# Batch 6's q moved ahead of the first scores, negated maxima loaded between the stacks, MLP weights loaded and split earlier

## Chip, cores and metric

The kernel runs on one core of one Trainium2 chip. The metric is the device time of one execution in microseconds (us), the median of several runs of the same program.

## What is computed

Eight batches of 256 tokens with 256 features go through two layers. The first is a low-rank adapter whose weights are made for each batch from a condition vector. The second is a transformer block with conditioned layer norms, 16 heads of width 16, and an MLP of width 1024. Cut to what matters:

```python
dWd = ((h_lang @ Wdd.T + bdd) * 0.1).reshape(B, BN, D)
dWu = ((h_lang @ Wdu.T + bdu) * 0.1).reshape(B, D, BN)
down = relu(einsum('bld,bnd->bln', x, Wd + dWd) + bd)
x = x + einsum('bln,bdn->bld', down, Wu + dWu) + bu
# t, then cond = silu(t + c_embd) @ W_c.T + b_c, in six parts g1, b1, g2, b2, a1, a2
h = layernorm(x) * g1[:, None, :] + b1[:, None, :]
q, k, v = split(h @ W_qkv.T + b_qkv, 3)          # 16 heads of 16
attn = softmax(q @ k^T / 4)
x = x + ((attn @ v) @ W_o.T + b_o) * a1[:, None, :]
h = layernorm(x) * g2[:, None, :] + b2[:, None, :]
x = x + (gelu_tanh(h @ W_f1.T + b_f1) @ W_f2.T + b_f2) * a2[:, None, :]
```

## The kernel before

Most products are made in three passes of rounded operands: each float32 operand is cut into a high and a low part, and hi x hi, hi x lo and lo x hi are added up (`three`, lines 931 to 940). A high part is a copy by ScalarE (from PSUM with the bias, `q_high`, `k_high`, line 494; of weights, `weights_high`, line 529). A low part is the whole less the high part, by VectorE (`q_low`, `k_low`, line 716) or GpSimd (`low`, line 378).

The stages follow one another, but overlap:

- **Generated weights** (to about 50 us). 16 chunks of 1 MB come into a ring of 9 slots, and TensorE turns them into the adapters' weights. The slots are used again afterwards: slots 0 to 3 for the stacks, 4 and 5 for probabilities and q/k parts, 6 for `wf1_f` and later gelu's output, 7 for `xT`, `wf2_f` and gelu's high part.
- **Fronts** of batches 0 to 5 (to about 109 us). Each runs adapter, layer norm, transposes, q, k and v for a batch, in a loop `for b in range(FRONTS)` written out on each engine. Batches 6 and 7 have their q, k and v projected in the attention iterations 0 and 1, as filler between scores. From b = 2 on, row maxima of batch 0 are made in between (`early_max`).
- **Attention iterations** i = 0 to 7. In iteration i TensorE makes the transposed scores of batch i (`score_pair`, line 1115), two heads at a time, ScalarE their exponentials (line 638), TensorE the products with v (`values`, line 1133). Between them stand the scores of batch i + 1 for the row maxima (`max_pair`, line 1096, from n = LAG = 4 on; the maxima by VectorE, line 761), and parts of the MLP of batches i - 1 and i - 2 (`mlp_in`, `mlp_out`, through line 938). Behind the last scores: output projection, norm, the next part of the MLP.

The row maximum is subtracted inside the matmul: row 48 of a stack of q holds the negated maxima, and k's has ones. Three DMAs of each batch serve that. `save(b)` (line 254) writes q and k parts to DRAM. `stack(b, w, dst)` (line 262) reads them back in six DMAs, three parts for each of two row groups, in the layout of the stacks. `stack_negmax(b)` (line 269) loads the transposed negated maxima in two more. All DMAs are issued by SyncE, in the order of its program, into one queue. TensorE's order is written out by hand, and each engine waits on counting semaphores. TensorE waits for `stacked` ahead of the first `max_pair` of a batch, and for `m_stacked` ahead of its first scores.

Where the change touches it, SyncE's program was this: save(0) and the six and six of stack(0) behind wf1's load, then saves and the stack of batch 1, wf2's load between save(3) and save(4). In the iterations:

```python
                if i + 2 < B:
                    sp.wait_ge(st_done, 8 * (i + 1))
                    stack(i + 2, 0, q_stack)
                    stack(i + 2, 1, k_stack)
                if i + 1 < B:
                    stack_negmax(i + 1)
```

ScalarE takes wf1's high part in quarters at b = 1 to 4 of the fronts, and wf2's at n = 7, 9, 11, 13 of iteration 1; GpSimd takes the low part of each in one instruction over 128 x 2048, behind `base_of` in iterations 0 and 1. `relu(b + 3)` stands behind `copy_v(b)` on ScalarE, and TensorE's `up(b)` waits for it. `q_high(b)` writes into the buffer of batch b - 2, so for b = 2 to 5 it waits until save(b - 2) has landed.

Of the kernel before, what the change touches and what calls it, by code (L numbers as in the profile page):

```python
# [6 lines left out]
ALU = mybir.AluOpType  # L7
# [3 lines left out]
B = 8  # L11
P = 256
# [51 lines left out]
def build(nc, x_tok, x_feat, cols_in, hbd_in, ident_in, base_in, small_w, wc_in, wqkv_in, wf1_in, wdelta_in,  # L64
          wf2_in, wo_in, rows_in, bcrow_in, out):
    ctx = ExitStack()
    with ctx:
# [165 lines left out]
        def _(sp):  # L233
# [79 lines left out]
            sp.dma_start(wo_f[:, :], wo_in).then_inc(ld_wo, 16)  # L313
            sp.wait_ge(delta_done, NCHUNK)
            sp.dma_start(wf1_f[:, :], wf1_in).then_inc(ld_wf1, 16)

# [3 lines left out]
            stack(0, 0, q_stack)  # L320
            stack(0, 1, k_stack)
            save(1)
            save(2)
# [5 lines left out]
            save(3)  # L329
            sp.wait_ge(down_done, 4)  # L330
            sp.dma_start(wf2_f[:, :], wf2_in).then_inc(ld_wf2, 16)
            save(4)
# [6 lines left out]
            for i in range(B):  # L339
                if i == 1:  # L340
                    for p in range(2):
                        sp.wait_ge(qk_saved[p], 16 * (FRONTS // 2))
                    save(B - 1)
                if i == FRONTS - 2:
                    sp.wait_ge(qk_late_saved, 16 * 2)
                if i >= 2:
                    load_a12(i)
                    store(i - 2)
                if i + 2 < B:
                    sp.wait_ge(st_done, 8 * (i + 1))  # L350
                    stack(i + 2, 0, q_stack)
                    stack(i + 2, 1, k_stack)
                if i + 1 < B:
                    stack_negmax(i + 1)
                if i == 0:
                    save(B - 2)
# [6 lines left out]
        def _(pool):  # L363
# [25 lines left out]
            def weights_low(n, w, whole):  # L389
                pool.wait_ge(w_hi, n + 4)  # L390
                low(w[1][:, :, :].rearrange("p k n -> p (k n)"), whole[:, :],
                    w[0][:, :, :].rearrange("p k n -> p (k n)")).then_inc(w_lo, 1)

# [74 lines left out]
        def _(act):  # L468
# [140 lines left out]
            for b in range(FRONTS):  # L609
                if b == 0:  # L610
                    q_high(0)
                    k_high(0)
                h1T_high(b + 1)
                if b >= 1:
                    if b == FRONTS - 1:
                        copy_negmax(0)
                    q_high(b)
                    k_high(b)
                if 1 <= b <= 4:
                    weights_high(wf1, wf1_f, ld_wf1, b - 1, 4)  # L620
                copy_v(b)
                if b + 3 < B:
                    relu(b + 3)
                if b == 3:
                    act.wait_ge(a_saved, 16)
                    weights_high(wo, wo_f, ld_wo)

            for i in range(B):
                for n in range(NH):
# [14 lines left out]
                    if i == 0 and n == 3:  # L644
                        act.wait_ge(h1tr_done, B)
                        act.wait_ge(v_done, B - 2)
                        high_of(h1T[1][0], (B_H1, B_DN), B - 1, M_G1, M_B1, 2).then_inc(h1T_hi, 1)
                        q_high(B - 2, ACC)
                    if i == 0 and n == 8:
                        k_high(B - 2, ACC)  # L650
                    if i == 0 and n == 13:
                        copy_v(B - 2, ACC)
                    if i == 1 and n == 3:
                        copy_v(B - 1, ACC)
                    if i == 1 and n in (7, 9, 11, 13):
                        weights_high(wf2, wf2_f, ld_wf2, (n - 7) // 2, 4)
                copy_o(i, 1)
# [33 lines left out]
        def _(dve):  # L691
# [41 lines left out]
            def q_low(b, at_=B_Q):  # L733
                dve.wait_ge(q_hi, b + 1)
                low_part(parts(b)[:, 0, 1], parts(b)[:, 0, 0], at_, C_BQKV).then_inc(q_lo, 1)

            def k_low(b, at_=B_K):
# [118 lines left out]
            for b in range(FRONTS):  # L856
# [13 lines left out]
                if b == 0:  # L870
                    dve.wait_ge(pe_cond, 5)
                    modulation(4, M_BANKS[0])
                    dve.wait_ge(ld_wc2, 32)
                    dve.tensor_tensor(a_sb[:, :], PS[0:B, M_BANKS[1], :], a_sb[:, :], ALU.add).then_inc(dve_cond, 1)
            dve.wait_ge(h1tr_done, B)
            dve.wait_ge(h1T_lo, B - 1)
            whole_of(h1T_f, (B_H1, B_DN), B - 1, M_G1, M_B1, 2).then_inc(h1T_f_ready, 1)

            for i in range(B):
# [3 lines left out]
                for n in range(NH):  # L883
                    if i + 1 < B:
                        row_max(i + 1, n)
                    if i == 0 and n == 1:
                        q_low(B - 2, ACC)
                    if i == 0 and n == 5:
                        k_low(B - 2, ACC)
# [42 lines left out]
        def _(pe):  # L932
# [375 lines left out]
            for b in range(1, FRONTS):  # L1308
# [11 lines left out]
                early_max(b, 2)  # L1320

            pe.wait_ge(x1_ready, B)
            pe.wait_ge(q_lo, FRONTS)
            pe.wait_ge(k_lo, FRONTS)
            pe.wait_ge(v_ready, FRONTS)
            pe.wait_ge(negmaxT_ready, 1)
            for i in range(B):
# [5 lines left out]
                for n in range(0, NH, RT):  # L1333
# [8 lines left out]
                    if c >= 0 and n in (0, 2, 4, 8):  # L1342
                        mlp_out(c, (4, 5, 6, 6, 7)[n // 2])
                    if i == 0 and n in (0, 2):
                        project_q(B - 2, ACC, (n // 2,))
                    if i == 0 and n == 2:
                        h1_transpose(B - 1)
                    if i == 0 and n in (6, 8):
                        if n == 6:
                            pe.wait_ge(q_lo, B - 1)  # L1350
                        project_k(B - 2, ACC, (n // 8,))
                    if i == 0 and n in (10, 12):
# [131 lines left out]
```

## Time and profile before

| | us |
|---|---|
| median of 3 runs | 350.43 (348.76 to 350.51) |
| the profiled execution | 353.8 |
| its span, first to last instruction | 352.0 |
| TensorE matmuls busy | 315.5 (90%) |
| TensorE weight loads busy | 242.4 (69%) |
| VectorE busy | 208.5 (59%) |
| ScalarE busy | 208.6 (59%) |
| GpSimd busy | 105.2 (30%) |

The profile is of one execution. Engines are named PE (TensorE), PEld (its weight loads, which overlap the matmuls), ACT (ScalarE), DVE (VectorE), POOL (GpSimd) and SP (SyncE; SPq is its queue of DMA issues). L1115 is line 1115 of the kernel. Granted clock is the share of full speed that TensorE was given, 1.00 for 2.4 GHz and 0.50 for 1.2 GHz. A wait is put down to what ended it.

### The profile page before, as it was taken

How to read it: one execution, taken by the hardware profiler on the slowest of the kernel's cores; microseconds unless marked ns; L12 is line 12 of the kernel's file. 1: busy time of each engine (PE TensorE's matmuls, PEld its weight loads, DVE VectorE, ACT ScalarE, POOL GpSimd, SP SyncE). 2: the span in 40 equal slices, each digit the busy share in tenths (PEclk: the TensorE clock that was granted, in tenths of full speed). 3: DMA queues.
4: the chain of work that ended last, by engine and by line, in shares of the span. 5: the costliest groups of instructions: out<-in, count | busy, mean ns of one | idle time of the engine just before them, and what ended most of it. 6: DMA issues, size and time to landing. Idle time of an engine off the chain costs nothing.

```text
span 352.0 us, 6673 instructions
## 1 busy us (share of the span) xinstructions
PE 315.5 (90%) x2624; PEld 242.4 (69%) x2624; DVE 208.5 (59%) x416; ACT 208.6 (59%) x418; POOL 105.2 (30%) x92
## 2 busy tenths in 40 slices
PE   0698878998998898699999999999999999999996
PEld 0232238796887567456877977977977977966896
DVE  0031227766994566367767777767767777731743
ACT  0332024475655463457876876876876876886661
POOL 4000046643531800245034034034034044044130
PEclk9999999999998589659999999999999999999999
DMA  7999999889995019705706807806905801001000
GB/s 254 426 424 417 419 387 415 346 130 295 156 359 205 0 33 133 256 3 85 98 2 135 107 2 135 107 3 133 110 2 130 112 2 61 2 2 61 2 33 30
DMA packets 18623, 52.89 MB, mean 150 GB/s; under 512 B 2960, under 2 KB 5648, under 8 KB 15136
## 3 DMA queue, kind: packets, MB, share of 16 engines
q1 hardware_dynamic: 18592, 52.47, 54.7%
q8 instruction: 21, 0.34, 0.5%
q14 instruction: 10, 0.08, 0.1%
HBM read 41.82 MB, written 10.50 MB: 149 GB/s over the span
## 4 chain that ended last, share of the span: by engine, by line
PE 55%; DMA 19%; ACT 9%; DVE 6%; SPq 5%; issue 3%; POOL 3%; ACTq 0%; DVEq 0%; POOLq 0%
PE PS L938 24%; PE PS L1133 9%; DMA q_stack<-negmaxT 8%; PE PS L1115 7%; DMA ring<-wdelta_in 5%; PE PS L1096 4%; PE PS L1235 4%; SPq L262 3%; DMA k_stack<-qk_scr 2%; DMA base<-base_in 2%; ACT probs L638 2%; ACT h2T_hi L486 2%; DMA qk_scr<-qk_parts 2%; PE PS L976 1%; POOL wf_lo L378 1%
## 5 line engine op out<-in xcount | busy, mean ns | idle before, releaser
L761 DVE TENSOR_REDUCE negmax<-PS 128x2 f32<-128x512 f32 x128 | 82.4, 686 | 24.2 <-PE PS L1096 21.3
L638 ACT ACTIVATE probs<-PS 128x512 f32<-128x512 f32 x128 | 69.4, 597 | 39.8 <-PE PS L1115 39.2
L1115 PE MATMUL PS<-q_stack,k_stack 49*128 49x256 f32 x256 | 35.2, 357 | 8.2 <-DMA q_stack<-negmaxT 3.7
L366 POOL TENSOR_TENSOR rs<-ve,neghalf 128x2 f32<-128x2 f32 x16 | 13.4, 840 | 92.7 <-DVE ve L705 92.1
L938 PE MATMUL PS<-wf_hi,g_hi 128*128 128x256 f32 x128 | 38.8, 303 | 0.0
L938 PE MATMUL PS<-h2T_hi,wf_hi 128*128 128x256 f32 x124 | 38.5, 310 | 0.0
L1115 PEld LDWEIGHTS PS<-q_stack,k_stack 49*128 49x128 f32 x256 | 21.4, 206 | 23.2 <-ACT probs L638 10.9
L1133 PE MATMUL PS<-probs,v_all 128*32 128x256 f32 x512 | 37.2, 411 | 0.2 <-ACT probs L638 0.2
L1235 PE MATMUL PS<-ring,hbd 128*32 128x512 f32 x128 | 26.0, 692 | 11.9 <-DMA base<-base_in 10.8
L938 PE MATMUL PS<-wf_lo,g_hi 128*128 128x256 f32 x128 | 36.2, 283 | 0.0
L938 PE MATMUL PS<-wf_hi,g_lo 128*128 128x256 f32 x128 | 36.1, 282 | 0.0
L938 PE MATMUL PS<-h2T_lo,wf_hi 128*128 128x256 f32 x124 | 35.2, 284 | 0.0
L938 PE MATMUL PS<-h2T_hi,wf_lo 128*128 128x256 f32 x124 | 35.2, 284 | 0.0
L1096 PE MATMUL PS<-k_stack,q_stack 48*128 48x256 f32 x256 | 29.9, 314 | 2.7 <-DMA k_stack<-qk_scr 1.6
L1096 PEld LDWEIGHTS PS<-k_stack,q_stack 48*128 48x128 f32 x256 | 21.4, 204 | 11.6 <-DVE negmax L761 9.3
L559 ACT ACTIVATE gelu_f<-PS,cols 128x256 f32<-128x256 f32 x64 | 26.4, 465 | 3.5 <-PE PS L1189 3.0
L693 DVE TENSOR_TENSOR g_lo<-gelu_f,g_hi 128x512 fp32r<-128x512 f32 x32 | 21.9, 689 | 9.1 <-ACT g_hi L568 9.1
L938 PEld LDWEIGHTS PS<-wf_hi,g_hi 128*128 128x128 f32 x128 | 24.3, 190 | 3.4 <-DVE g_lo L693 0.2
L801 DVE SCALAR_TENSOR_TENSOR w_ad<-PS,base 128x512 f32<-128x512 f32 (+1 forms) x9 | 8.5, 960 | 28.9 <-PE PS L1244 26.1
L938 PEld LDWEIGHTS PS<-h2T_hi,wf_hi 128*128 128x128 f32 x124 | 23.8, 192 | 2.6 <-DVE negmax L761 1.0
L938 PEld LDWEIGHTS PS<-wf_lo,g_hi 128*128 128x128 f32 x128 | 24.4, 191 | 0.0
L938 PEld LDWEIGHTS PS<-wf_hi,g_lo 128*128 128x128 f32 x128 | 24.4, 191 | 0.0
(136 smaller groups left out, 669.2 us busy)
## 6 DMA issues: line engine op xcount, KB each, us to landing
ring<-wdelta_in SPq DMA_DIRECT2D x15, 1024.0 KB, 17.3
qk_scr<-qk_parts SPq DMA_DIRECT2D x7, 1024.0 KB, 6.7
q_stack<-qk_scr SPq DMA_DIRECT2D x48, 128.0 KB, 4.6
k_stack<-qk_scr SPq DMA_DIRECT2D x48, 128.0 KB, 7.6
wf_f<-wf_in SPq DMA_DIRECT2D x2, 1024.0 KB, 14.8
a<-a_scr SPq DMA_DIRECT2D x8, 256.0 KB, 3.3
out<-X SPq DMA_DIRECT2D x7, 256.0 KB, 2.6
ring<-wdelta_in SPq DMA_DIRECT2D x2, 512.0 KB, 19.8
```

The lines of the kernel that those rows point to most:

```text
L262: sp.dma_start(dst[b % 2][row:row + DH].rearrange("d e g n -> d e (g n)").bitcast(FP32), qk_scr[b, :, r, :, w, part].rearrange("e d n -> d ...
L366: pool.tensor_tensor(rs[:, :], ve[:, :], neghalf[:, :], ALU.pow).then_inc(rs_ready, 1)
L559: last = act.activation(gelu_f[:, f, :], PS[:, f1_bank(c, m), f % 2 * P:(f % 2 + 1) * P], ACT.Gelu_apprx_tanh, bias=column(C_BF1 + f))
L638: act.activation(probs[s % 2][:, j].rearrange("p t q -> p (t q)"), bank(S_BANKS[n % 3]), ACT.Exp, scale=DH ** -0.5).then_inc(exp_done, 1)
L693: return dve.tensor_tensor(lo, x, hi.bitcast(FP32), ALU.subtract)
L761: dve.tensor_reduce(negmax[:, :, r * NE * G + e * G + g], bank2(banks[n % len(banks)]), AX.X, ALU.max, negate=True).then_inc(sm_read, 1)
L801: dve.scalar_tensor_tensor(w_ad[:, :, c0:c0 + nc_].rearrange("p b c -> p c b"), at_.rearrange("p (c b) -> p c b", b=B), DELTA_SCALE, base[ ...
L938: m = pe.matmul(out_, lhs[a], rhs[c], start=first and i == 0 and a == c == 0, stop=last and i == n - 1 and a == 1, **kw)
L1096: m = pe.matmul(PS[:, banks[(n + r) % len(banks)], t * P:(t + 1) * P], q_stack[b % 2][row:row + MROW, e, g, t * 128:(t + 1) * 128], k_stac ...
L1115: m = pe.matmul(PS[:, S_BANKS[(n + r) % 3], t * P:(t + 1) * P], k_stack[i % 2][row:row + MROW + 1, e, g, t * 128:(t + 1) * 128], q_stack[i ...
L1133: m = pe.matmul(PS[32 * j:32 * j + 32, VAL, s % 2 * P:(s % 2 + 1) * P], v_all[:, i, t, c:c + 32], probs[s % 2][:, j, t, :], start=t == 0, ...
L1235: m = pe.matmul(PS[to:to + 32, b2 % 2, :], hbd[:, k, :], data[:, k, j, :], start=k == 0, stop=k == KH - 1)
```

## The change

Batch 6's q is projected in whole right ahead of the first scores, and VectorE makes both of its parts (`q_high_low`); k's two tiles move from n = 6 and 8 to n = 2 and 4, and ScalarE's and VectorE's parts of k with them; h1's transposes of batch 7 from n = 2 to n = 0. The negated maxima are issued between the q part and the k part of the stack of batch i + 2. The loads of wf1 and wf2 go behind stack(0) on SyncE. ScalarE takes wf1's quarters at b = 2, 3, 3 and 4, wf2's at n = 9, 11, 13, 15 of iteration 0. GpSimd takes the low part of weights in pieces of 512 columns.

```diff
@@ SyncE
             sp.dma_start(wo_f[:, :], wo_in).then_inc(ld_wo, 16)
-            sp.wait_ge(delta_done, NCHUNK)
-            sp.dma_start(wf1_f[:, :], wf1_in).then_inc(ld_wf1, 16)
...
             stack(0, 0, q_stack)
             stack(0, 1, k_stack)
+            sp.dma_start(wf1_f[:, :], wf1_in).then_inc(ld_wf1, 16)
+            sp.wait_ge(down_done, 4)
+            sp.dma_start(wf2_f[:, :], wf2_in).then_inc(ld_wf2, 16)
             save(1)
             save(2)
...
             save(3)
-            sp.wait_ge(down_done, 4)
-            sp.dma_start(wf2_f[:, :], wf2_in).then_inc(ld_wf2, 16)
             save(4)
...
                     stack(i + 2, 0, q_stack)
-                    stack(i + 2, 1, k_stack)
                 if i + 1 < B:
                     stack_negmax(i + 1)
+                if i + 2 < B:
+                    stack(i + 2, 1, k_stack)
@@ GpSimd, weights_low
-                low(w[1][:, :, :].rearrange("p k n -> p (k n)"), whole[:, :],
-                    w[0][:, :, :].rearrange("p k n -> p (k n)")).then_inc(w_lo, 1)
+                for c in range(0, whole.shape[1], 512):
+                    last = low(w[1][:, :, :].rearrange("p k n -> p (k n)")[:, c:c + 512], whole[:, c:c + 512],
+                               w[0][:, :, :].rearrange("p k n -> p (k n)")[:, c:c + 512])
+                last.then_inc(w_lo, 1)
@@ ScalarE, fronts
-                if 1 <= b <= 4:
-                    weights_high(wf1, wf1_f, ld_wf1, b - 1, 4)
+                if b == 2:
+                    weights_high(wf1, wf1_f, ld_wf1, 0, 4)
+                if b == 3:
+                    weights_high(wf1, wf1_f, ld_wf1, 1, 4)
                 copy_v(b)
+                if b == 4:
+                    weights_high(wf1, wf1_f, ld_wf1, 3, 4)
                 if b + 3 < B:
                     relu(b + 3)
                 if b == 3:
                     act.wait_ge(a_saved, 16)
                     weights_high(wo, wo_f, ld_wo)
+                    weights_high(wf1, wf1_f, ld_wf1, 2, 4)
@@ ScalarE, iterations
-                        q_high(B - 2, ACC)
-                    if i == 0 and n == 8:
+                    if i == 0 and n == 5:
                         k_high(B - 2, ACC)
+                    if i == 0 and n >= 9 and n % 2 == 1:
+                        weights_high(wf2, wf2_f, ld_wf2, (n - 9) // 2, 4)
...
-                    if i == 1 and n in (7, 9, 11, 13):
-                        weights_high(wf2, wf2_f, ld_wf2, (n - 7) // 2, 4)
@@ VectorE
+            def q_high_low(b, at_):
+                dve.wait_ge(q_done, b + 1)
+                dve.wait_ge(up_done, B)
+                for f in range(KT):
+                    last = dve.tensor_scalar(parts(b)[:, 0, 0][:, f, :], PS[:, at_, f * P:(f + 1) * P],
+                                             column(C_BQKV + f), None, ALU.add)
+                last.then_inc(q_hi, 1)
+                q_low(b, at_)
...
+            q_high_low(B - 2, ACC)
             dve.wait_ge(h1tr_done, B)
...
-                    if i == 0 and n == 1:
-                        q_low(B - 2, ACC)
-                    if i == 0 and n == 5:
+                    if i == 0 and n == 3:
                         k_low(B - 2, ACC)
@@ TensorE
             pe.wait_ge(x1_ready, B)
+            project_q(B - 2, ACC)
             pe.wait_ge(q_lo, FRONTS)
...
-                    if i == 0 and n in (0, 2):
-                        project_q(B - 2, ACC, (n // 2,))
-                    if i == 0 and n == 2:
+                    if i == 0 and n == 0:
                         h1_transpose(B - 1)
-                    if i == 0 and n in (6, 8):
-                        if n == 6:
+                    if i == 0 and n in (2, 4):
+                        if n == 2:
                             pe.wait_ge(q_lo, B - 1)
-                        project_k(B - 2, ACC, (n // 8,))
+                        project_k(B - 2, ACC, (n // 4,))
```

## Rows read from the trace of the kernel before

**Rows 1.** Timeline of PE; in brackets the wait before and its releaser.
```profile
84.37 0.50 PE L1096 MATMUL PS<-k_stack,q_stack 48*128 48x256 f32 x4 [1.56 <-DMA k_stack<-qk_scr]
...
85.29 1.03 PE L962 MATMUL PS<-w_ad,downT 128*128 128x256 f32 x4
...
109.87 0.50 PE L1115 MATMUL PS<-q_stack,k_stack 49*128 49x256 f32 x4 [1.14 <-DVE qk_parts L716]
...
143.36 0.80 PE L1115 MATMUL PS<-q_stack,k_stack 49*128 49x256 f32 x4 [3.32 <-DMA q_stack<-negmaxT]
...
175.77 0.50 PE L1115 MATMUL PS<-q_stack,k_stack 49*128 49x256 f32 x4
...
179.24 0.40 PE L1096 MATMUL PS<-k_stack,q_stack 48*128 48x256 f32 x4
```

**Rows 2.** Windows: busy us by engine, PE's granted clock, DMA share, GB/s.
```profile
110.00:112.00 2.00, 2.00 (x16) 1.59 (x17) 0.00 (x0) 1.33 (x3) 0.00 (x0) 0.98 0.79 328
142.00:144.00 2.00, 0.64 (x4) 0.50 (x4) 1.56 (x5) 0.00 (x0) 1.02 (x2) 0.66 0.94 325
...
109.87:143.36 33.49, 28.12 (x225) 21.42 (x225) 19.57 (x40) 15.57 (x33) 9.11 (x6) 0.79 0.49 92
143.36:175.77 32.41, 30.40 (x236) 23.11 (x236) 18.34 (x35) 22.70 (x45) 9.94 (x7) 0.75 0.49 103
175.77:202.52 26.75, 26.49 (x258) 21.54 (x258) 19.95 (x38) 20.18 (x39) 7.91 (x8) 1.00 0.50 80
```

**Rows 3.** The same view while wf2 is loaded.
```profile
100.00:102.00 2.00, 2.00 (x15) 1.53 (x14) 2.00 (x5) 0.93 (x3) 1.28 (x1) 1.00 1.02 418
```

**Rows 4.** Timeline of SyncE's DMA issues.
```profile
64.25 0.33 SPq L254 DMA_DIRECT2D qk_scr<-qk_parts  x1
...
131.92 4.06 SPq L262 DMA_DIRECT2D k_stack<-qk_scr  x6
136.03 1.35 SPq L269 DMA_DIRECT2D q_stack<-negmaxT  x2
...
161.52 2.67 SPq L262 DMA_DIRECT2D q_stack<-qk_scr  x6
...
168.44 1.33 SPq L269 DMA_DIRECT2D q_stack<-negmaxT  x2
```

**Rows 5.** Timeline of ScalarE: a quarter of wf1, relu(5), q_high(3), maxima of batch 1.
```profile
81.26 0.63 ACT L529 ACTIVATE wf_hi<-wf_f 128x512 fp32r<-128x512 f32 x1
...
82.84 0.47 ACT L473 ACTIVATE downT<-PS,cols 128x256 f32<-128x256 f32 x1 [0.21 <-PE PS L953]
...
88.41 0.84 ACT L494 ACTIVATE qk_parts<-PS,cols 128x256 fp32r<-128x256 f32 x2 [0.99 <-PE PS L938]
...
134.62 0.37 ACT L538 ACTIVATE negmaxT<-PS 16x256 fp32r<-16x256 f32 x1 [2.11 <-PE PS L1105]
```

**Rows 6.** Chain that ended last, in order of time: start, us, what.
```profile
64.25 6.68 DMA qk_scr<-qk_parts
...
76.53 7.71 DMA k_stack<-qk_scr
...
136.74 6.58 DMA q_stack<-negmaxT
...
161.99 4.58 POOL wf_lo L378
...
195.66 6.48 PE PS L938 x54
```

**Rows 7.** Groups by line and form: VectorE's tensor_scalar from PSUM.
```profile
L746 DVE TENSOR_SCALAR h2T_f<-PS,mod 128x256 f32<-128x256 f32 x16 | 8.6, 543 | 15.0 <-PE PS L976 14.6
```

**Rows 8.** The tile q_stack, 160 to 175 us: its DMAs.
```profile
DMA to landing us min/median/max: 3.2/4.5/5.8
```

**Rows 9.** Waits of PEld, 144 to 330 us: total, times, longest.
```profile
PEld PS L1115 <- DMA q_stack<-negmaxT: 1.4, 4, 0.5
```

**Rows 10.** Timeline of VectorE: h2 of batch 0 is normalised.
```profile
142.87 0.73 DVE L710 TENSOR_SCALAR h<-X,mv,rs 128x256 f32<-128x256 f32 x2
```

## The prediction

> **What bounds the kernel now.** I read the busy shares and the granted clock first, then the chain of waits in order of time, then the timelines of TensorE (PE), SyncE's queue, ScalarE and VectorE around each wait, and last what each transfer took to land. PE sets the end, in two ways. It stands still at three places that the change touches: 1.56 us until the first stacks of batch 0 have landed, 1.14 us before the first scores (for the last k_low), and 3.32 us before the scores of batch 1, for the negated maxima [rows 1]. And it runs at the lower of its two levels (1.2 instead of 2.4 GHz) behind the last two. The mean granted clock is 0.79 from the first scores to the next iteration, 0.75 in iteration 1, 1.00 in iteration 2 [rows 2]. A share x of the time at half clock gives a mean of 1 - x/2, so iteration 0 holds 0.42 x 33.5 = 14.1 us of it and iteration 1 holds 0.50 x 32.4 = 16.2 us. The short stretches show the falls: 0.98 in 110 to 112, 0.66 in 142 to 144 [rows 2], so each follows a wait of PE. Against that, the wait of 1.56 us at 84.4 was followed by no fall in the window above; the fall is a risk of a wait, not a certain result of one.
>
> **Part 1: the two weight loads.** wf1's 1 MB (1.05 MB) goes behind the stack of batch 0. At 418 GB/s it takes 2.5 us [rows 3]. Save(0) was issued at 64.25 and took 6.68 us to land with wf1 ahead of it [rows 4, 6]. Without it I expect about 2.0 us less (between nothing and the full 2.5; the queue still holds other loads). So stack(0), whose last k part landed at 76.53 + 7.71 = 84.2 [rows 6], lands at 82.2, and PE's wait of 1.56 us goes. That is the gain, and it isn't kept. wf1 now lands 2.5 us behind the stack, at 84.7, but ScalarE wants its first quarter in b = 2, where it stood at 81.26 [rows 5]. ScalarE's queue is in order: behind that wait stand copy_v(2) and relu(5), and PE's up(5) waits for relu(5). From the piece's start to relu's end it was 82.84 + 0.47 - 81.26 = 2.05 us, 0.21 of it a wait that falls away [rows 5], so relu(5) ends at 84.7 + 1.84 = 86.5 and up(5), which began at 85.29 [rows 1], begins 1.2 us later. The next in line agrees: wf2 (2.5 us) and wf1 now also stand ahead of save(1), which lands at 84.7 + 2.5 + 2.5 = 89.7, and q_high(3), which ran at 88.41 [rows 5] into the buffer that save(1) reads, waits for it: 1.3 us late, of which VectorE's own work just before q_low(3) hides a part. The two waits overlap in effect. PE, which waited 1.56 us up to 84.37, now does that score pair (0.4) and the transposes (0.5) from 82.8 on and waits from 83.7 to 86.5, 2.8 us. Term: **+1.2 us**, bounds -1.6 (if wf1 is early enough) and +4 (if PE's new wait also brings the clock down; the fronts are dense, so it should come back soon). Wf2's load leaves SyncE's queue between save(3) and save(4); 0.4 us of issue, hidden.
>
> **Part 2: batch 6's q ahead of the first scores.** Its 12 matmuls need about 12 x 0.12 = 1.44 us (54 such take 6.48 [rows 6]). The wait before the first scores is 1.14 us, and k_low(5), for which PE waited, is untouched, so the block fills the wait and sets the first scores back by 0.3 to 0.4. Term: **+0.4**. In iteration 0 the same 12 leave the slots n = 0 and 2, where they ran at the low clock, on which I count the double, 0.22 us each: **-2.6**. VectorE makes both parts now. The part that replaces ScalarE's is a tensor_scalar from PSUM, which the trace has with two column operands: 0.54 us [rows 7]. With the two q_low of 0.45 that is 2.0 us. PE has score pair 0, the h1 transposes and pair 2 (0.45 + 0.5 + 0.45) to do meanwhile, so what remains is a wait of about 0.6 us before k's first tile (bounds 0 and 1.0). Nothing of VectorE's own work is late by it: the h1T_f of batch 7 and the first row maxima stand behind it in its queue and are needed only after exp 3. ScalarE is freed of 0.83 us. The Trainium skill, "VectorE: DVE Perf Modes", section on the TRN2 errata, prices a PSUM source at 120 + N cycles, 0.39 us for N = 256; the row shows 0.54. By the page q would be ready 0.3 us earlier; the measurement decides.
>
> **Part 3: wf2's four pieces** go from iteration 1 (n = 7 to 13) to iteration 0 (n = 9 to 15), 4 x 0.53 = 2.1 us of ScalarE (0.63 each by itself [rows 5], some 0.1 less in a row), and the GpSimd part in four instead of one. In iteration 1 GpSimd's piece ran 161.99 to 166.57 [rows 6] and the first gelu stood 0.3 us behind it; now it starts when base_of(1) is done, near 149. Term **-0.3**. Splitting costs GpSimd at most a few tenths of a us for each start; it has idle time on both sides: nothing on the path. If PE is fast in iteration 0, ScalarE becomes what paces it, and these 2.1 us are on its way (below).
>
> **Part 4: the maxima between the stacks.** Transposed maxima of batch 1 are in SBUF at 134.62 + 0.37 = 135.0 [rows 5]. Before, SyncE issued k's six (131.92 to 135.98) ahead, the maxima at 136.03, and they landed at 136.74 + 6.58 = 143.3, behind 12 stack transfers [rows 4, 6]. Now they are issued at 135.0 with only the six of q ahead, all of which have been issued by 131.9 and land at most 5.8 us after issue (137.7) [rows 8]; the maxima land at about 136.4 + 3.2 = 139.6 at the latest. PE has work until 140.0. So the wait of 3.32 us goes: **-3.3**. In the later iterations the waits of this kind were 1.4 us in four [rows 9]: **-1.0**, the rest being PE's own order.
> What is late next: k's six. They now wait behind the maxima, which in iteration 1 come at 168.44, 1.4 us after SyncE was through with k before. Six transfers on an empty queue land 8.2 us after the first issue (q's: 161.52, last issued at 163.9, + 5.8) [rows 4, 8]. So k's of batch 3, issued from 169.8, have landed at 178.0, and the first max_pair wanted them at 179.24, 3.47 us after the iteration's start [rows 1]: 1.2 us of slack, nothing lost. Between iterations 0 and 1 it is tighter: issued from 136.4, landed at 144.6, wanted at 140.0 + 3.5 = 143.5. But h2 of batch 0 is normalised only at 143.6 [rows 10], and its transposes stand ahead of that max_pair, so the pair could not run before 144.1. Some 0.5 us is lost to the stack and 1.2 to h2, in the place of the 3.3: PE now idles in small pieces, 2.2 of the first 5 us, instead of in one.
>
> **Part 5: the clock**, which weighs most. With the first wait filled by dense matmuls I expect no fall at 111.9. Then 14.1 - 2.6 = 11.5 us of iteration 0 run twice as fast, at most -5.7; ScalarE's 2.1 us of wf2 pieces, its 16 exps of 0.54 and VectorE's maxima take back about 1.8: **-3.9**, so -6.5 with the 12 matmuls. In iteration 1 full clock would give at most 16.2 / 2 = 8.1, less the 1.7 us of waits that stay: **-6.4**. But 2.2 us of idle time within 5 stay there, in pieces, and 1.14 us in one piece was enough ahead of the first fall. I take it that the clock still falls there.
>
> **The sums**, against the profiled execution (353.8 us, its span 352.0 and 1.8 around it). Common terms: +1.2 + 0.4 - 2.6 - 0.3 - 3.3 - 1.0 = -5.6. Likeliest: -5.6 - 3.9 = -9.5, 344.3. The profiled execution is 1.0% above the median of the runs shown (350.43), so I scale: 344.3 x 350.43 / 353.8 = **341 us**.
>
> **Rivals.**
> (A) Both falls go: -5.6 - 3.9 - 6.4 = -15.9, 337.9, scaled 334.7. For it: both of the long waits are gone. Against: the 2.2 us of idle pieces in iteration 1. Chance 0.20.
> (B) The forecast, 341: first fall gone, second there. 0.38.
> (C) Both falls stay, or the new wait of 2.8 us in the fronts brings one there (+3 on B): -5.6 gives 348.2, scaled 344.9; B with +3 gives 344. For it: 1.14 us of waiting was enough once. 0.25.
> (D) Nothing measurable: part 1 costs its upper bound of 4 us, and both falls stay: 349 to 350. 0.08.
> (E) Slower, by one mechanism: the k stacks land late in every iteration. It decides from 9.4 us after the first issue (169.8 to 179.2), where I have 8.2; beyond about 10.5 us PE would wait over 1.1 us at the first max_pair of each of iterations 1 to 6, as long as the wait before the first fall. Were the clock then low in each of iterations 2 to 6 as it was in iteration 1 (26.75 against 32.4 us [rows 2], 5.7 with another mix of work, take 4), it would be 5 x (4 + 1.1) = 25 us, against the -5.6: about 370 after scaling. For it: the last k part of batch 0 took 7.71 us behind q's, so a part can take long. Against: q's are out of the way by then. 0.09.
>
> **Chances and range.** Faster by over 0.5% (about what a measurement of this kernel can tell from no change): A, B, C, 0.83. Within 0.5%: D, 0.08. Slower: E, 0.09. The range reaches from A to the upper bound of C: 334.5 to 348.5, which leaves E, most of D and the far side of A outside.
>
> **What would show it.** In the profile after: PE's first scores near 111.3 with the maxima landed and no DMA wait ahead of batch 1's scores; a wait of PE of about 2.8 us before up(5), released by relu, and ScalarE idle for wf1's DMA near 81 to 85; granted clock near 1.00 in iteration 0 and below 0.85 in iteration 1; iteration 0 near 23.5 us long from first scores to its last projection (30.0 before); no wait for k_stack from iteration 2 on. I am wrong if ScalarE doesn't wait for wf1 (part 1), if the clock falls in iteration 0 all the same or stays up in iteration 1 (part 5), or if L1096 waits for k_stack (part 4).

## The result, and the profile after

| | before | after |
|---|---|---|
| median, 7 runs each | 350.51 us (348.76 to 353.01) | 347.17 us (345.23 to 349.16) |
| profiled execution, its span | 353.8, 352.0 us | 345.23, 343.4 us |
| ratio after to before | | 0.9898, 95% interval 0.985 to 0.9946 |

The kernel is 1.0% faster. The forecast was 341 us, 2.7% faster: the sign is right, the size is not, though 347.17 lies inside the stated range. A ratio sets a kernel's executions against those of the kernel before that were taken beside them; it leaves out executions over 1.5% above the fastest of their kernel, which the medians keep. On the profiles alone the change takes 8.6 us off the span, where the sum had 9.5. Both the agreement there and the miss in the medians need an explanation.

The timeline of PE after, the rows that answer to [rows 1] (columns: start, length, then in brackets the wait before and its releaser):

```profile
82.20 0.50 PE L1110 MATMUL PS<-k_stack,q_stack 48*128 48x256 f32 x4
...
87.29 1.84 PE L976 MATMUL PS<-w_ad,downT 128*128 128x256 f32 x4 [4.00 <-ACT downT L475]
...
113.77 0.50 PE L1129 MATMUL PS<-q_stack,k_stack 49*128 49x256 f32 x4
...
137.21 0.50 PE L1129 MATMUL PS<-q_stack,k_stack 49*128 49x256 f32 x4 [0.16 <-DVE h L798]
...
143.39 0.80 PE L1110 MATMUL PS<-k_stack,q_stack 48*128 48x256 f32 x4 [1.39 <-DVE negmax L776]
...
167.85 0.50 PE L1129 MATMUL PS<-q_stack,k_stack 49*128 49x256 f32 x4
```

All three waits of [rows 1] are gone: none for the first stack, none before the first scores, 0.16 us before batch 1's. One new one of 4.00 us stands before up(5), and one of 1.39 us for VectorE's maxima in iteration 1. The windows (us busy of each engine, granted clock, DMA share, GB/s), beside [rows 2]:

```profile
84.00:86.00 2.00, 0.00 (x0) 0.00 (x0) 0.03 (x1) 0.31 (x1) 0.00 (x0) 1.00 1.01 418
86.00:88.00 2.00, 0.71 (x2) 0.64 (x3) 0.00 (x0) 2.00 (x6) 0.00 (x0) 0.89 1.02 430
88.00:90.00 2.00, 2.00 (x8) 1.05 (x7) 0.80 (x2) 1.06 (x3) 0.86 (x1) 0.50 1.00 422
90.00:92.00 2.00, 2.00 (x14) 2.00 (x15) 1.93 (x7) 0.00 (x0) 1.12 (x2) 0.76 0.55 220
...
113.77:137.21 23.44, 21.58 (x214) 16.28 (x213) 17.25 (x33) 16.38 (x35) 8.93 (x8) 1.00 0.42 101
137.21:167.85 30.64, 27.96 (x238) 21.25 (x238) 21.18 (x44) 20.52 (x41) 10.83 (x10) 0.83 0.59 130
167.85:194.16 26.31, 26.07 (x256) 21.25 (x255) 19.68 (x38) 20.19 (x39) 7.63 (x7) 1.00 0.46 82
```

Iteration 0 is 23.44 us at full clock where it was 33.49 at 0.79. Iteration 1 is 30.64 at 0.83 where it was 32.41 at 0.75. And the clock now falls in the fronts, right behind the new wait. What PE waits for there is told by ScalarE's timeline (beside [rows 5]), by SyncE's (beside [rows 4]) and by the chain (beside [rows 6]):

```profile
85.69 0.63 ACT L531 ACTIVATE wf_hi<-wf_f 128x512 fp32r<-128x512 f32 x1 [4.85 <-DMA wf_f<-wf_in]
...
92.04 0.84 ACT L496 ACTIVATE qk_parts<-PS,cols 128x256 fp32r<-128x256 f32 x2 [2.98 <-PE PS L952]
```

```profile
73.95 0.97 SPq L320 DMA_DIRECT2D wf_f<-wf_in  x1
...
132.03 1.35 SPq L269 DMA_DIRECT2D q_stack<-negmaxT  x2
133.43 2.78 SPq L262 DMA_DIRECT2D k_stack<-qk_scr  x6
```

```profile
63.71 4.64 DMA qk_scr<-qk_parts
73.95 11.72 DMA wf_f<-wf_in
```

Save(0) lands in 4.64 us for 6.68, the 2.0 us that the sum had. wf1, issued at 73.95, lands at 85.67, and ScalarE stands for it for 4.85 us with copy_v(2) and relu(5) behind. SyncE issues the maxima at 132.0 and k's six behind them.

The spans, piece by piece: the first scores are 3.9 us later (113.77 for 109.87), iteration 0 is 10.05 shorter, iteration 1 is 1.77 shorter, and the rest to the end goes from 176.23 to 175.55, 0.7 shorter. That is -8.6.

Set beside the sum's own terms, this agreement is in part luck. The sum had 1.6 for the first scores (1.2 + 0.4), -9.8 for iteration 0 (-2.6 - 3.9 - 3.3), -0.3 for iteration 1 and -1.0 for the rest. The first scores cost 2.3 us more than that, and iteration 1, whose granted clock rose from 0.75 to 0.83 without the sum counting on it, gave 1.5 us back.

### The profile page after: what moved, and what is told of

Read it like the earlier page. It is cut to its first block, busy times and chain, and to the rows that moved or that the text cites. A ratio compares the mean times of both kernels' runs of the same rounds, so it can differ in the third digit from the quotient of the medians.

```text
span 343.4 us, 6676 instructions
## 1 busy us (share of the span) xinstructions
PE 309.3 (90%) x2624; PEld 238.0 (69%) x2624; DVE 209.3 (61%) x418; ACT 207.0 (60%) x416; POOL 106.2 (31%) x98
## 4 chain that ended last, share of the span: by engine, by line
PE 69%; DMA 12%; ACT 7%; DVE 6%; issue 2%; SPq 2%; POOL 1%; ACTq 0%; DVEq 0%; POOLq 0%
PE PS L952 34%; PE PS L1147 9%; PE PS L1129 7%; PE PS L1110 5%; DMA ring<-wdelta_in 5%; PE PS L1249 5%; DMA wf_f<-wf_in 3%; DMA base<-base_in 2%; ACT h2T_hi L488 2%; PE PS L1157 2%; ACT probs L645 2%; PE PS L983 2%; SPq L262 1%; PE PS L976 1%; DMA qk_scr<-qk_parts 1%
## 5 line engine op out<-in xcount | busy, mean ns | idle before, releaser
L1147 PE MATMUL PS<-probs,v_all 128*32 128x256 f32 x512 | 36.0, 401 | 0.2 <-ACT probs L645 0.2
L1129 PE MATMUL PS<-q_stack,k_stack 49*128 49x256 f32 x256 | 33.0, 337 | 2.5 <-ACT probs L645 1.8
L1129 PEld LDWEIGHTS PS<-q_stack,k_stack 49*128 49x128 f32 x256 | 19.7, 190 | 16.9 <-ACT probs L645 10.6
L1110 PE MATMUL PS<-k_stack,q_stack 48*128 48x256 f32 x256 | 29.2, 307 | 2.2 <-DVE negmax L776 2.0
L1110 PEld LDWEIGHTS PS<-k_stack,q_stack 48*128 48x128 f32 x256 | 20.5, 195 | 11.2 <-DVE negmax L776 9.5
```

The source lines that it names most:

```text
L1110: m = pe.matmul(PS[:, banks[(n + r) % len(banks)], t * P:(t + 1) * P], q_stack[b % 2][row:row + MROW, e, g, t * 128:(t + 1) * 128], k_stac ...
L1129: m = pe.matmul(PS[:, S_BANKS[(n + r) % 3], t * P:(t + 1) * P], k_stack[i % 2][row:row + MROW + 1, e, g, t * 128:(t + 1) * 128], q_stack[i ...
L1147: m = pe.matmul(PS[32 * j:32 * j + 32, VAL, s % 2 * P:(s % 2 + 1) * P], v_all[:, i, t, c:c + 32], probs[s % 2][:, j, t, :], start=t == 0, ...
```

## The experiments

My theory after the result: (1) the loads cost far more than 1.2 us, through the wait for wf1 and the clock behind it; (2) the executions of one kernel differ by how long the clock is low, and the sum took a stretch from one that held much of it; (3) the maxima and q parts do what they were expected to do. The rivals stand in each run's expectation.

**The kernel before, again** (x1, no edit).

> The kernel before, once more, to see the span and the mean granted clock of each of its executions. Theory 1 (the profiled execution that the forecast was summed on held more low clock than most): executions near 349 to 350 us have a mean clock of 0.965 to 0.98 where the profiled one had 0.955 at 352.0 us of span, and a profile near 350 us shows one of the two low stretches shorter or absent. Theory 2 (all executions hold both stretches, and the forecast was wrong only in the change's own terms): the clock is 0.955 in all, whatever the time. Time ratio to before 1.00 by both.

Measured: ratio 0.9972 (0.9923 to 1.0021). The nine executions that the ratio counts went from 346.85 us at a mean clock of 0.970 to 351.97 at 0.961, and none of them had the 0.955 of the profile that I read. The profiled one, 351.03 us beside a median of 351.15, had a span of 349.2. These are its two waits of PE around the first scores, and its windows from there on:

```profile
110.10 0.50 PE L1115 MATMUL PS<-q_stack,k_stack 49*128 49x256 f32 x4 [1.61 <-DMA q_stack<-negmaxT]
...
115.75 0.51 PE L1115 MATMUL PS<-q_stack,k_stack 49*128 49x256 f32 x4 [1.78 <-ACT probs L638]
...
110.10:140.45 30.35, 24.36 (x225) 18.69 (x226) 19.44 (x40) 15.47 (x33) 9.15 (x6) 0.94 0.54 108
140.45:172.62 32.17, 30.63 (x238) 23.39 (x238) 18.19 (x35) 22.73 (x45) 9.79 (x7) 0.73 0.45 98
```

Iteration 0 is 3.1 us shorter here than in the profile that I read, with the same instructions: 0.94 of full clock for 0.79. So theory 1 of its expectation, which is (2) above, holds: one of the two low stretches was shorter. The fall of iteration 1 is there in both. Here the wait before the first scores was for the maxima of batch 0 and longer, 1.61 us for 1.14, and the clock stayed at 1.00 behind it; it fell at about 117 us, behind the wait of 1.78 us for exponentials.

**Only the maxima** (x2) between the stacks.

```diff
                     stack(i + 2, 0, q_stack)
-                    stack(i + 2, 1, k_stack)
                 if i + 1 < B:
                     stack_negmax(i + 1)
+                if i + 2 < B:
+                    stack(i + 2, 1, k_stack)
```

> The kernel before with one edit: negated maxima issued between the q and the k part of the stack. My sum gives 3.3 us at the scores of batch 1 and 1.0 later, so -4 us (0.988) if the clock in iteration 1 stays as it was, -10 us if it also stops falling. Rival (the k part lands late): PE waits for k_stack at its first row-maximum scores of each iteration, over 1 us each, and the time is the same or up to 6 us more.

Measured: 346.38 us against 352.9, ratio 0.9869 (0.9803 to 0.9934). Batch 1's scores come without the wait, and iterations 2 to 6 are 26.30 us each. PE waits 0.71 us for k_stack once, in iteration 1, and never after: the rival falls. The clock still falls in iteration 1:

```profile
144.75 0.50 PE L1097 MATMUL PS<-k_stack,q_stack 48*128 48x256 f32 x4 [0.71 <-DMA k_stack<-qk_scr]
...
139.92:171.02 31.10, 28.50 (x237) 21.65 (x237) 21.18 (x44) 22.59 (x45) 10.46 (x7) 0.84 0.59 130
```

**Only the loads** (x3) of wf1 and wf2, with the change's quarters on ScalarE.

```diff
-            sp.wait_ge(delta_done, NCHUNK)
-            sp.dma_start(wf1_f[:, :], wf1_in).then_inc(ld_wf1, 16)
...
             stack(0, 1, k_stack)
+            sp.dma_start(wf1_f[:, :], wf1_in).then_inc(ld_wf1, 16)
+            sp.wait_ge(down_done, 4)
+            sp.dma_start(wf2_f[:, :], wf2_in).then_inc(ld_wf2, 16)
...
             save(3)
-            sp.wait_ge(down_done, 4)
-            sp.dma_start(wf2_f[:, :], wf2_in).then_inc(ld_wf2, 16)
```

> The kernel before with the loads of wf1 and wf2 moved behind the stack of batch 0, and ScalarE's wf1 quarters at b = 2, 3, 3, 4. Theory (ScalarE stands for wf1 in b = 2, and relu(5) and PE's up(5) behind it): ACT waits 4 to 5 us on the DMA of wf1, PE 4.0 us before up(5), the clock falls there, +4 us (1.012). Rival (that wait is covered by slack in the fronts, and the stack's earlier landing pays it back): within 1 us of before.

Measured: 355.92 us against 352.9, ratio 1.0161 (1.0099 to 1.0222), a loss of 3.0 us by the medians and 5.7 by the ratio. ScalarE waited 4.50 us on wf1's DMA, PE 3.65 us before up(5), and the first scores came at 113.83. The window is iteration 0, in which no instruction was edited, and which ran at full clock in this execution:

```profile
87.62 1.61 PE L966 MATMUL PS<-w_ad,downT 128*128 128x256 f32 x4 [3.65 <-ACT downT L472]
...
142.11 0.50 PE L1119 MATMUL PS<-q_stack,k_stack 49*128 49x256 f32 x4 [2.73 <-DMA q_stack<-negmaxT]
```

```profile
113.83:142.11 28.28, 22.85 (x224) 17.70 (x224) 18.91 (x38) 15.48 (x33) 9.12 (x6) 1.00 0.56 114
```

So iteration 0 of the kernel before is 28.3 us without a fall and 33.5 with a long one. The 1.11 us wait before the first scores was there in this execution too (it is of the last k_low), and one of 1.79 us for exponentials 5.7 us later, and no fall followed either. Such a wait is a risk, as the one of 1.56 us was. Whether the full clock was chance or came of the edit upstream, one profile can't tell.

**The change with wf1's first quarter later** (x4) on ScalarE, out of b = 2.

```diff
-                if b == 2:
+                if b == 3:
                     weights_high(wf1, wf1_f, ld_wf1, 0, 4)
-                if b == 3:
-                    weights_high(wf1, wf1_f, ld_wf1, 1, 4)
                 copy_v(b)
                 if b == 4:
-                    weights_high(wf1, wf1_f, ld_wf1, 3, 4)
+                    weights_high(wf1, wf1_f, ld_wf1, 2, 4)
...
-                    weights_high(wf1, wf1_f, ld_wf1, 2, 4)
+                    weights_high(wf1, wf1_f, ld_wf1, 1, 4)
+                if b == 4:
+                    weights_high(wf1, wf1_f, ld_wf1, 3, 4)
```

> The changed kernel with ScalarE's first wf1 quarter out of b = 2 (quarters at b = 3, 3, 4, 4), loads as in the change. Theory: wf1 has landed long before 94 us, PE's wait of 4.0 us before up(5) and the low clock behind it go, and the time falls by 4 to 5 us against the change, to about 342.5 (0.977 of before). Rival (the saves, now behind 2 MB of weights, hold q_high(3)): ACT waits for save(1)'s DMA at q_high(3), and only 1 to 3 us are gained.

Measured: 343.49 us, ratio 0.9807 (0.9753 to 0.986), about 0.9% below the changed kernel's ratio. The rival is right about what takes over. The wait for wf1 is gone, and the next in line, which the prediction had named, holds q_high(3), and through VectorE PE:

```profile
91.08 1.57 ACT L496 ACTIVATE qk_parts<-PS,cols 128x256 fp32r<-128x256 f32 x4 [5.26 <-DMA qk_scr<-qk_parts]
```

```profile
94.73 0.50 PE L1110 MATMUL PS<-k_stack,q_stack 48*128 48x256 f32 x4 [3.28 <-DVE negmax L776]
...
94.00:104.00 10.00, 9.27 (x58) 7.88 (x59) 8.55 (x21) 4.96 (x12) 5.28 (x5) 0.83 1.09 153
```

So another wait stands in its place, 3.28 us for 4.00, and a fall follows it too (0.83 in the window).

**The change with the loads as before** (x5; and ScalarE's quarters at b = 1 to 4).

```diff
             sp.dma_start(wo_f[:, :], wo_in).then_inc(ld_wo, 16)
+            sp.wait_ge(delta_done, NCHUNK)
+            sp.dma_start(wf1_f[:, :], wf1_in).then_inc(ld_wf1, 16)
...
             stack(0, 1, k_stack)
-            sp.dma_start(wf1_f[:, :], wf1_in).then_inc(ld_wf1, 16)
-            sp.wait_ge(down_done, 4)
-            sp.dma_start(wf2_f[:, :], wf2_in).then_inc(ld_wf2, 16)
...
             save(3)
+            sp.wait_ge(down_done, 4)
+            sp.dma_start(wf2_f[:, :], wf2_in).then_inc(ld_wf2, 16)
```

> The changed kernel with the loads of wf1 and wf2 and ScalarE's quarters of wf1 back where they were before; all else as changed. Theory: without the wait of 4 us before up(5) the first scores come at about 110.3 and the rest is as in the changed kernel, so the time is 4 us below it, about 342 (0.972 of before). Rival (the early wf2 is what makes the rest fast): wf2's pieces of ScalarE in iteration 0 wait for its load, and iteration 0 is over 1 us longer than the 23.4 us of the changed kernel.

Measured: 341.61 us against 353.97, ratio 0.9659 (0.9602 to 0.9716). The changed kernel has 0.9898 and, in a second comparison, 0.9885, so moving the loads costs it 2.3 to 2.4%. Iteration 0 doesn't need the early load:

```profile
110.50:133.77 23.27, 21.66 (x213) 16.29 (x213) 17.09 (x33) 16.36 (x35) 8.91 (x8) 1.00 0.44 101
133.77:164.87 31.10, 28.50 (x238) 21.65 (x238) 21.19 (x44) 20.49 (x41) 10.81 (x11) 0.84 0.61 128
```

**Only the q move** (x6). The edit is the change's parts for `q_high_low`, `project_q` ahead of the scores, and h1's and k's new slots; loads, maxima and wf2's pieces stay as before.

```diff
             pe.wait_ge(x1_ready, B)
+            project_q(B - 2, ACC)
             pe.wait_ge(q_lo, FRONTS)
...
+            q_high_low(B - 2, ACC)
             dve.wait_ge(h1tr_done, B)
```

> The kernel before with only batch 6's q moved (and k and h1 with it). Theory (the wait of 1.1 us before the first scores is filled, the 12 matmuls leave iteration 0, and the clock stays up there in every execution): iteration 0 without its last wait goes from 27 to 30 us to 23.5, so -3 to -5 us (0.986 to 0.99 of before), and the 3.3 us wait for the maxima stays. Rival (VectorE's two parts ahead of h1's and the maxima hold PE): PE waits over 1 us for VectorE before k's first tile, and the time is within 1 us of before.

Measured: 347.42 us against 353.97, ratio 0.9842 (0.9791 to 0.9893). Iteration 0 is 26.08 us with its last wait of 3.00, so 23.1 without it, and its clock 0.98. In no profile of a kernel with this edit (eight kernels, nine profiles) was the clock of iteration 0 below 0.98; the kernel before had 0.79, 0.94 and, with single edits elsewhere, 0.88 and 1.00. The move takes away two kinds of wait at once, the one before the first scores and, in iteration 0, those for exponentials (1.30 us in the profile of before, 1.78 in x1; in the changed kernel none of PE's in iteration 0 reaches 0.5 us). Which of them kept the clock up, no run separates.

```profile
136.97 0.80 PE L1122 MATMUL PS<-q_stack,k_stack 49*128 49x256 f32 x4 [3.00 <-DMA q_stack<-negmaxT]
...
110.89:136.97 26.08, 21.56 (x212) 16.25 (x212) 19.56 (x41) 14.52 (x31) 9.20 (x6) 0.98 0.62 117
```

**The change with the maxima behind k again** (x7).

```diff
                     stack(i + 2, 0, q_stack)
+                    stack(i + 2, 1, k_stack)
                 if i + 1 < B:
                     stack_negmax(i + 1)
-                if i + 2 < B:
-                    stack(i + 2, 1, k_stack)
```

> The changed kernel with the negated maxima issued behind the k part again. Theory: PE waits 3 us before batch 1's scores, and +4 to +5 us against the change (about 351 to 352 where it has 347). Rival (with the small pieces of idle time after it, part of the 3.3 us is only moved): +2 us or less.

Measured: 352.14 us against 353.97, ratio 0.9963 (0.993 to 0.9996). Against 0.9898 and 0.9885 that is 2.3 to 2.8 us, under what I expected, and the intervals overlap a little. The wait is there as expected, and iteration 0 with it 26.47 us for 23.44:

```profile
141.31 0.80 PE L1128 MATMUL PS<-q_stack,k_stack 49*128 49x256 f32 x4 [3.19 <-DMA q_stack<-negmaxT]
```

Iteration 1 took 30.36 for 30.64, so nothing of the wait was only moved. From iteration 2 to the end this profile has 177.93 us for 175.55, so the later iterations gain from the order of the maxima too. The spans differ by 6.2 us, and I can't say from this run why the ratio shows less than half of that.

**Iteration 1 filled** (x8, with the loads as before) with 22 matmuls that nobody reads.

```diff
+                    if i == 1 and n in (2, 4, 6):
+                        if n == 6:
+                            pe.wait_ge(v_ready, B)
+                        for k in range(12 if n == 6 else 5):
+                            pe.matmul(PS[:, ACC if n == 6 else M_BANKS[0], 0:P], wqkv[0][:, 0, 0:128],
+                                      h1T[1][0][:, 0, :], start=True, stop=True)
                     if i == 1 and n == 4:
                         h2_transpose(a)
```

> As x5_old_loads, with 22 matmuls more in iteration 1, whose results nobody reads: 5 behind the second score pair, 5 and 12 ahead of the next two row-maximum scores, where PE waits for exp, h2 and VectorE. Theory (the pieces of idle time there bring the clock down): the granted clock of iteration 1 is 0.95 or more, and it takes 27 us for 30.6, so 3 us less than x5_old_loads in spite of 2.6 us more of matmuls. Rival (the clock falls for another reason, such as the short score matmuls themselves): the clock is 0.83 as before, and iteration 1 is 1 to 3 us longer.

Measured: 338.59 us against 353.97, ratio 0.9582 (0.9546 to 0.9619), the fastest of all. Against x5's 341.61, in the same comparison, it is 3.0 us, as expected. Iteration 1:

```profile
134.14:161.23 27.09, 26.94 (x258) 21.86 (x258) 21.19 (x44) 20.47 (x41) 10.88 (x10) 1.00 0.69 149
```

More work, 4 us less time: idle time of PE early in iteration 1 (in x5 pieces and one wait of 1.21 us, filled together here) was what brought the clock down. The Trainium skill says in "TensorE: Matmul & The Clock Gate", section "What's actually happening", that the throttled state is the default and activity releases it. By that rule unread matmuls are as good as others, and the trace agrees: 1.00 for 0.84. The six executions of this kernel also lie closest together, 338.01 to 339.71.

**The change, again** (x9).

> The changed kernel once more, beside the two below on one chip. By the ratios so far (0.990 for it, 0.966 for x5_old_loads) it stands near 0.99 of before. Theory: each of its profiles shows PE's wait of about 4 us before up(5) and the low clock behind it. Rival (the wait depends on how the transfers fall in one execution): the wait is under 2 us in this one.

Measured: 347.15 us against 352.63, ratio 0.9885 (0.9841 to 0.993), PE's wait before up(5) 4.21 us. The wait belongs to the kernel, not to one execution. The low clock behind it lasted longer than in the first profile of the change (0.66 for 0.83 from 84 to 94 us), and the first scores came at 115.15 for 113.77.

```profile
88.11 2.07 PE L976 MATMUL PS<-w_ad,downT 128*128 128x256 f32 x4 [4.21 <-ACT downT L475]
...
84.00:94.00 10.00, 5.89 (x27) 4.84 (x28) 3.70 (x10) 3.95 (x10) 1.97 (x2) 0.66 0.85 345
115.15:138.58 23.43, 21.58 (x213) 16.27 (x213) 17.24 (x33) 16.36 (x35) 8.92 (x8) 1.00 0.45 101
138.58:169.39 30.81, 28.22 (x236) 21.38 (x237) 21.18 (x44) 20.50 (x41) 10.81 (x10) 0.83 0.59 130
```

**The change with the wait before up(5) filled** (x10).

```diff
                 h1_transpose(b + 1)
+                if b == 3:
+                    pe.wait_ge(x1_ready, 5)
+                    pe.wait_ge(h1T_hi, 4)
+                    for k in range(32):
+                        pe.matmul(PS[:, B_UP, 0:P], wqkv[0][:, 0, 0:128], h1T[1][0][:, 0, :], start=True, stop=True)
                 up(b + 2)
```

> The changed kernel with 32 matmuls more (3.8 us, results read by nobody) ahead of up(5), in the time that PE waits for relu(5). It parts the two costs of the loads. Theory: the wait itself stays, but the clock doesn't fall behind it, so the time is 1 to 2 us below the changed kernel's. Rival (only the wait costs, the fronts are not bound by PE): the same time, within 0.7 us.

Measured: 342.66 us beside x9's 347.15, ratio 0.9749 (0.97 to 0.9798): 4.5 us, more than twice the expected. ScalarE still waits for wf1, 4.19 us (5.06 in x9), and up(5) begins at 88.25 (88.11 in x9), so the wait itself stays. PE's clock stays up, and up(5) takes 1.03 us for 2.07:

```profile
88.25 1.03 PE L976 MATMUL PS<-w_ad,downT 128*128 128x256 f32 x4
...
86.00:88.00 2.00, 2.00 (x19) 2.00 (x18) 0.00 (x0) 1.67 (x5) 0.00 (x0) 1.00 1.02 426
88.00:90.00 2.00, 2.00 (x15) 1.48 (x14) 0.68 (x1) 1.71 (x4) 0.22 (x1) 1.00 1.00 422
...
136.57:165.56 28.99, 26.72 (x236) 20.65 (x236) 21.17 (x44) 20.55 (x41) 10.82 (x10) 0.88 0.63 138
```

The first scores come at 113.13 for x9's 115.15, 2.0 us of the gain. Iteration 1 is 28.99 us at 0.88 for 30.81 at 0.83, another 1.8: with a fall, when it comes matters too, and that shifts with everything ahead of it. I hadn't foreseen those 1.8 us. The kernel with the quarter later (x4) has 29.65 at 0.88 without any filling, so they need not come from it. The 32 matmuls are extra work whose results nothing reads, as are the 22 of the run before.

**wf1 behind save(2)** (x11), on top of the filled iteration 1, as a try at keeping the earlier save(0) without its price. ScalarE's quarters of wf1 stand at b = 3, 3, 4 and 4, as in the kernel with the quarter later; the diff shows the load alone, against the kernel with the filled iteration.

```diff
-            sp.wait_ge(delta_done, NCHUNK)
-            sp.dma_start(wf1_f[:, :], wf1_in).then_inc(ld_wf1, 16)
...
             save(2)
+            sp.dma_start(wf1_f[:, :], wf1_in).then_inc(ld_wf1, 16)
```

> As x8_fill_iteration_1, with wf1's load behind save(2) and its quarters at b = 3, 3, 4, 4, so that neither save(0) nor save(1) stands behind a weight. Theory: save(0) and stack(0) land 2 us sooner, PE's wait of 1.3 to 1.5 us for the stack goes and nothing takes its place, 1.3 us less than x8_fill_iteration_1: about 0.954 of before. Rival (wf1 comes too late for its first quarter at about 90 us, and copy_v(3) stands behind it): 1 us or more slower than x8_fill_iteration_1.

Measured: 341.24 us, ratio 0.9699 (0.9639 to 0.9759), 1.2% above x8. The rival is right: the wait for wf1 has only moved to b = 3, and PE waits 3.27 us behind it.

```profile
95.03 0.63 ACT L531 ACTIVATE wf_hi<-wf_f 128x512 fp32r<-128x512 f32 x1 [5.08 <-DMA wf_f<-wf_in]
```

## Why the forecast was right in kind and wrong in size

**Part 1 (the loads), the step that failed.** The term was +1.2 us. Measured: first scores 3.9 us later in the profile, of which the q block was to be 0.4, and the part of the execution ahead of the fronts ran 0.5 us earlier (save(0) was issued at 63.71 for 64.25). That makes about +4.0 for the loads, against 3.0 us between the spans of the kernel with the old loads (340.4) and of the change (343.4), 5.6 between their medians, and 2.3 to 2.4% of before (8 us) between their ratios, which were taken beside different runs of before. Why the ratios show the most is open; 3 to 8 us is what the runs allow, all of it above 1.2. The mechanism was named link by link and is what the trace shows: save(0) lands 2.0 us sooner, ScalarE stands for wf1, PE before up(5). Three sizes were off. I had wf1 landed 2.5 us behind the stack, at 84.7. It landed at 85.67, and relu(5) ran at once behind copy_v, so up(5) began at 87.29 for 86.5, and PE waited 4.00 us where I had 2.8. And I had kept the clock's fall there for the far bound and a rival. It fell in all four profiles in which this wait stood unfilled (the change twice, the loads alone, and the maxima behind), and also behind the waits of about 3.3 us that took its place in x4 and x11. Its price in the fronts is 2.0 us by the first scores of x9 and x10; filling the wait was worth 4.5 us in the median, the rest of it further on and not traced to the fall. My reason against a fall, that the fronts are dense and 1.56 us of waiting had passed without one, weighed a wait of 2.8 us by a shorter one. The second link (q_high(3) behind save(1)) was hidden by the first, as I had it, and x4 shows it: take the first away, and 5.26 us of the second stand there.

**The base of the sum, the other step that failed.** I summed on an execution 3.4 us above the median and then scaled the whole by 350.43/353.8. That presumes that the excess is spread evenly over the kernel. It sat in one of the terms. x1 shows iteration 0 at 30.35 us, x3 at 28.28, where the profile of before had 33.49, so the -3.9 us for "no fall in iteration 0" was at most a saving of some executions. The -2.6 for the 12 matmuls leaned on the same low clock. Without its last wait, iteration 0 of x3 is 25.55 us at full clock, 2.1 above the changed kernel's 23.44, where the two terms had 6.5. The profile after was also the fastest of its seven, 1.9 us below their median. The two offsets, 3.3 and 1.9 us, are the difference between -8.6 in the profiles and -3.3 in the medians.

The second profiles, x1 of before and x9 of the change, stand within 0.4 us of their medians. Between them the terms come out so:

| us | the sum | x1 to x9 |
|---|---|---|
| first scores | +1.6 | +5.05 |
| iteration 0 | -9.8 | -6.92 |
| iteration 1 | -0.3 | -1.36 |
| from iteration 2 on | -1.0 | -0.97 |
| together | -9.5 | -4.2 |

So the loads and the saving in iteration 0 missed by about 3 us each, and iteration 1 paid one back.

**Part 2 (q) right about the move.** No wait before the first scores, iteration 0 at 1.00, 23.44 us where I had 23.5. VectorE's tensor_scalar took 0.88 for two, 0.44 each. I had 0.54 by the nearest row. An estimate from the cycle counts in the Trainium skill, "VectorE: DVE Perf Modes", section on the TRN2 errata, is 0.39. The measured one is between. Alone the move is worth 1.6%.

**Part 3 (wf2's pieces) not shown.** ScalarE took the four pieces in iteration 0, which with them is 23.44 us, and 23.1 in x6 without them and without its last wait. No run separates the 0.3 us that the term claims.

**Part 4 (the maxima) right about the wait.** The wait of 3.32 us is 0.16, iterations 2 to 6 are 26.3 each, from iteration 2 on it is 0.7 us less in all (1.0 from x1 to x9; I had 1.0), and PE waits for no k_stack. But the text leaves 1.7 us of idle time in the place of the 3.3, and the sum takes off the whole 3.3. The idle time that came was for other things: 0.69 us for exponentials, 0.43 for h2 and 1.39 for VectorE's maxima. Rival E, the slower side, found nothing to stand on: 0.71 us of PE waiting for k_stack in x2 is the most that any run showed in an iteration.

**Part 5 (the clock) right in its signs, not in its price.** The clock is up in iteration 0 and still down in iteration 1. In the first 5 us of iteration 1 PE is idle for 1.34 us (I had 2.2), and the 1.39 us for the maxima stand right behind. x8 shows that filling idle time there keeps the clock up. For the first half only the outcome is shown: x1's wait of 1.61 us before the first scores and x3's of 1.11 were followed by no fall, so "1.14 us was enough" held for one execution and not for others. That the clock in iteration 1 would rise at all, 0.75 to 0.83, was not in the sum.

Of the rivals C came nearest: its 344.9, and its second branch, the fall in the fronts, which I had combined with B at +3. But C's 344.9 assumed that both falls of before stay, and the one in iteration 0 went, so its nearness is luck. The likeliest case should have held the fall in the fronts.

## What to carry to other kernels

When a load is moved behind others in a queue, write down the first instruction that reads it, and all that stands behind that instruction on its in-order engine; here a copy with time to spare held a relu that TensorE needed, and 2 us gained at the stack cost 4 and more. When executions of one kernel differ by their clock, take the base of a sum from more than one profile, and don't count a clock stretch as saved unless it is in all of them. A wait of TensorE costs its length and perhaps a low clock behind it, so where the wait can't be removed, filling it can pay, even with matmuls that nobody reads (ratios: 0.9885 with the wait, 0.9749 with it filled, 0.9659 with it removed).

## What the runs showed of the hardware

- Unread matmuls pay: 22 of them in iteration 1 took its clock from 0.84 to 1.00 and 3.0 us off the median; 32 in the fronts took 4.5 us off, though up(5), which had waited, began no earlier (88.25 for 88.11).
- A wait of 1.1 us was followed by a low clock in one execution (0.79 over iteration 0) and not in another (1.00 in x3) of the same order of matmuls there. Waits of 3.27 to 4.21 us in the fronts were followed by one in each of six profiles. Later single waits of 1.26 us (x7) and 1.45 us (x3), in iterations of otherwise busy PE, were followed by none.
- Six of the executions (the loads alone, the old loads, q alone, the two filled ones and wf1 behind save(2)) have a granted clock of 0.83 from 50 to 60 us, where before and after have 1.00. Five (x1, x4, x7, x9 and x10) have a low stretch between 15 and 30 us, down to 0.50 from 20 to 25 in x10. No edit touches an instruction there, so I take both for chance. The comparisons of iterations above are free of them, those of whole spans are not, but save(0) was issued between 63.71 and 64.97 us in all thirteen profiles, so they are worth 1.3 us at most by then.
- The maxima's 8 KB took 6.58 us to land behind twelve stack parts; issued between them they were there when PE came.
